# Turning the softmax maxima of a two-layer attention kernel once per group, by products in column tiles

## The edit

The maxima of both query halves of a cross group are split, turned and placed together, after the group's second unit; self groups have one unit as before. The turning is no longer four (or two) 128 x 128 bf16 transposes into a bf16 view of the bank: each 128-column block is turned by four products, each with 32 columns of neg_part as the stationary operand and the identity as the moving one, in column tiles 0, 32, 64 and 96, to an fp32 result. The order strings are rearranged (one excerpt of them is shown).

```diff
+GROUP_END = {n: i for i, n in enumerate(n for n, (u, b, g, p) in enumerate(UNITS) if p == T_KEYS[u] // TQ - 1)}
+GROUP_OF = [i for i, n in enumerate(GROUP_END) for _ in range(T_KEYS[UNITS[n][0]] // TQ)]
+END_OF = [n for n in GROUP_END for _ in range(T_KEYS[UNITS[n][0]] // TQ)]
 AT_ONCE = [END_UNIT[s] - 1 for s in SEGMENTS[:2] + SEGMENTS[-1:]]
 RING = [x for t in range(TILES) for x in [("max", t)]
-        + [("turn_max", n) for n in ((t - UNIT - 2) // UNIT,) if t % UNIT == 2 and t > UNIT and n not in AT_ONCE]
+        + [("turn_max", n) for n in ((t - UNIT - 2) // UNIT,) if t % UNIT == 2 and t > UNIT and n in GROUP_END and n not in AT_ONCE]
         + [("turn_max", n) for n in AT_ONCE if t == UNIT * n + UNIT - 1]]
...
 STREAM = [x for ring in RING for x in ([("score", ring[1], i) for i in range(products(ring[1]))] if ring[0] == "max" else [])
-          + [ring] + ([("neg", ring[1] // UNIT)] if ring[0] == "max" and ring[1] % UNIT == UNIT - 1 else [])]
+          + [ring] + ([("neg", ring[1] // UNIT)] if ring[0] == "max" and ring[1] % UNIT == UNIT - 1 and ring[1] // UNIT in GROUP_END else [])]
...
     "PE": (
-        "KKKKKKKKKKCKKKCKGKKKKGKCKGKKKKKDKKKKGKKKKKKGDGCAAAAGDAAAAKGAADAAAADAAADAAEEEEAAGAAEEEEADEAEAAEAEWEAA"
+        "KKKKKKKKKKCKKKCKGKGKKCGGKKDKKKKKCKKKGKKGDKKKKAAAAGDAAAAKGAADAAAADAAADEEAAEEAAGEEEAEAADKEAEAAEEAWEAE"
...
             def neg_split(n):
-                neg, less, zero = neg_in(neg_max, n), neg_in(neg_rest, n), neg_in(zeros, n)
-                parts = [neg_at(n, j) for j in range(3)]
+                i = GROUP_END[n]
+                neg, less, zero = [tile.rearrange("p (q s e) -> p q s e", q=QT, e=2)
+                                   for tile in (neg_max[:, i % 2, :], neg_rest[:, i % 2, :], zeros[:, :])]
+                rows = neg_part[:, i % 2, :, :, :].rearrange("p q s (e r) -> p q s e r", r=HALF)
+                parts = [rows[:, :, :, :, NEG_AT + STEP * j] for j in range(3)]
...
             def place(n):
...
-                u, b, g, qt = UNITS[n]
+                u, b, g, _ = UNITS[n]
                 i = RING_AT["turn_max", n]
-                turned_neg = ps[:, i % 2, :].bitcast(bf16)
-                q = slice(0, TQ) if u == "self" else slice(qt * P, qt * P + P)
-                width = q.stop - q.start
-                rows = q_stack[u][:, b % 2, 2 * g:2 * g + 2, q]
+                turned_neg = ps[:, i % 2, :]
+                rows = q_stack[u][:, b % 2, 2 * g:2 * g + 2, :]
...
                 nc.vector.scalar_tensor_tensor(rows, rows, keep[:, :],
-                                               turned_neg[:, 0:2 * width].rearrange("p (s q) -> p s q", s=2),
+                                               turned_neg[:, 0:2 * TQ].rearrange("p (s q) -> p s q", s=2),
                                                ALU.mult, ALU.add).then_inc(ring_done, 1)
...
             def find_max(t):
                 n, j = t // UNIT, t % UNIT
                 u, _, _, qt = UNITS[n]
-                i = RING_AT["max", t]
-                if j == 0 and n >= 2:
-
-                    dve.wait_ge(neg_parted, 4 * (n - 1))
+                i, group = RING_AT["max", t], GROUP_OF[n]
+                if j == 0 and group >= 2 and (u == "self" or qt == 0):
+
+                    dve.wait_ge(neg_parted, 4 * (group - 1))
...
             def score_t(n, kt):
...
-                    i = n // UNIT + (1 if u == "cross" and p == 0 else 0)
-                    pe.wait_ge(ring_done, RING_AT["turn_max", i] + 1)
+                    pe.wait_ge(ring_done, RING_AT["turn_max", END_OF[n // UNIT]] + 1)
...
             def turn_max(n):
-                u, _, _, p = UNITS[n]
-                i = RING_AT["turn_max", n]
-                pe.wait_ge(neg_parted, 4 * (n + 1))
+                i, group = RING_AT["turn_max", n], GROUP_END[n]
+                pe.wait_ge(neg_parted, 4 * (group + 1))
                 pe.wait_ge(ring_done, i - 1)
-                if n == 0:
+                if group == 0:
                     pe.wait_ge(ident_set, 1)
-                out = ps[:, i % 2, :].bitcast(bf16)
-                qts = range(QT) if u == "self" else [p]
                 for s in range(2):
-                    for a, qt in enumerate(qts):
-                        at = (s * len(qts) + a) * P
-                        last = nc.tensor.transpose(out[:, at:at + P], neg_part[:, n % 2, qt, s, :], ident16[:, :])
+                    for qt in range(QT):
+                        at = (s * QT + qt) * P
+                        for j in range(GROUP):
+                            cols = slice(V_WIDTH * j, V_WIDTH * j + V_WIDTH)
+                            last = mm(ps[cols, i % 2, at:at + P], neg_part[:, group % 2, qt, s, cols], ident16[:, :],
+                                      start=True, stop=True, tile_position=(0, V_WIDTH * j))
                 last.then_inc(ring_made, 1)
```

More of the change, by code:

```diff
@@ L213 @@
     "SP": (
-        "CCDCCGGDGDDGDDDDCDDDDDDGGGCCCGDDDDDDDCCGCDCCCCCCCCCCCCLYLZG"
+        "CCCCDGGGDDDDGDDCDDDDDDDGCCCGGGDDDDDDDCCCGCCCDCCCCCCCCCGLYLZ"
     ),
     "POOL": (
-        "GCADAAADAAGACAADAAACAAAAAAAAAAAAAACAACAAAAAAACAAACAAAAAAAAAA"
+        "GACDAAAADAAGCAADACAAAAAAAAACACAAAAACAACAAAAA"
     ),
     "ACT": (
-        "CCGGCGCGDCCGDGDGDDCDEEEEGEEWEEDGWEEEEGWEEEEDWGDGCDCEEGEECDEECWEGEGEEWEEEEEWEGWCGCGCEEGEEGEEEECEEGEEW"
-        "GEEEEEEGEWEGEEEEEGEWEEDGEEEEGEEWEEEEWECEEECWEECEEWEECGEEWCEEEECELECEECEEWELCEEELECEWELELEEELECEEWEEE"
@@ L222 @@
-        "EEELEEWEELEWCEEECEEWCEEEECEWECEEWCEEEELCEECLCWEELEECELLELECELEEEWEEELEELWEEEEEEEEELWEELEEEECLEEECWEE"
-        "CEEEECEEWEECLEELEEWEELEEEEEELWLCYYCCYCYCYLYZLZYYZLZLZZLLZZLYYLLYYZYYZYZZZZYZYZZ"
+        "CCGGCGCGDCCGDGDDGDDEEEGECEEWEEDGWEEEEWEEEEGDWGDGCCEEDEECGEEWDCGEEGEEWEEEEWEEWGCDGCGCEEGEEEEGECEGEEWE"
+        "EGEEEEEEGWEEGEEEGEEEWEGEEEEEGEWEEEEWECEGEEECWEECEEWEECWEECEEEEEECLCEECEEWELECELEEECEWELLEEELCEEEWEEE"
+        "EEELEEWEELECEWEEECECWEEEECWEECWEECEEEELECECLWCEELEECEELLELCELEEWEEEELEELEWEEEEEEELEWEELEEECELECEEWEE"
@@ L224 @@
+        "CEEEELCEEWEECELEEEWEELEEEEEELWLCYYCCYCCYYLYZLZYYZLLZZZLLZZLYYLLYYZYYZYZZZZYZYZZ"
     ),
     "DVE": (
[L226 to L229, removed]
@@ L230 @@
-        "LZZZZZLLYYZYZYYZZLYZZ"
+        "CCGCGGGDDAAADAAAAAAAADDAAAAAWAAADWCAAAWAAGAAWAAGAAAADACDCAAGAWACAADAAWAAAAWAAAWAAAACGAAAACAACAGAACAA"
+        "AAWAAAAAAAAAWAGAAAAAAAWAAAAGAAAAAAAWAAAAACAWAAAAWAACCAWAAAAWAACAAAAAACALAACACAWACLAALAALAAAACWAAAAAA"
+        "WAALAAAAALAAWAALACAAAAWALLCAACWAAALAWAAALCAAACAWLAAALAACLLAALLAAWAACCAACAAALAAAAAWAALAAAALAWAALLAALA"
+        "AALAAAAWLAACLAALAAAWCAACAAAAAAAWCALWLWLLCYLYCCLYYLLCLYLLZLLYZYZZYYYZYZYZLZZYYYZZYYLZLLZZZLZZYYZYYZYZ"
+        "LZYZZ"
     ),
@@ L243 @@
-        "YZZLYZYZZ"
+        "KKKKKKKKKKCKKKCKGKGKKCGGKKDKKKKKKCKKKGKKGDKKKKAAAAGDAAAAKGAADAAAADAAADEEAAEEAAGEEEAEAADKEAEAAEEAWEAE"
+        "AEAAEWGAWEAEAEEGWEEEEAWEEAEAEWEAEAEAEADAAWAAAAGWDGAACADCEAEAAEAEGCAAEEEAAECAWEAAEEAEADCAEAEEAEAWGAAA"
+        "GEEEEWAEEEAEWDEAEAEEWEAEEAEWGAAWAWAACGACCGACAEEEAEGAEEAEEGEAEAEEWAEEEAECAGEAEEAEWEAEEAEWGEAEAEWAEEEA"
+        "AEEGEAEEAEWAEEAEEGWEAEAEAEWAEEAGAEAEAAGEAEEAEAWAAEEAWEAEAAAEEEEAAWAEEAAEAEGAEAEAWAEAEEAEAGEAEAWAEAEA"
+        "WAEECEAEEEACAWCEAEEAEWAEEEAECWEAEEAEWEAEAEEWCAWEAEAEECWAEEAEECEAEAEEWAEEEAECLACCEAEEEACLEAEEAEWEAEEA"
@@ new lines @@
+        "ELWEAECLEAEACWEAEAEEWEAEAEELLEAEWAEAELEAAAEEAECAWEAAAEEAEWEAEAEEAWLEEEAEAWAEAEAEEALEAEEAAEALAWAEAEEA"
+        "EAWLEAAEEAEAWCAAEAECLAEEEAECEAEWACWEAEEAELWEAEAEECEAEEEAWCWAALWACEAEAEEWCAEEEAELEEEECAEEEAEWALACAWCE"
+        "CAEEAEWLCAEEEAELLEAEAEEWAEEEAELCALEAEEAELWAEEAEELEAEWAEEEAELEAEAWAAWEAEEEALWEAEAEELEAEWEAEALAEEEEALL"
+        "EAEWEAEAEELWAEEEAELAEEEECAWCAAEECEEEEWAEEEAECWEAELLEAEEAEWEAEACEEAEEAWEAEAEECWEAEEECEEEEAWWEEEELEEEE"
+        "LWEEEELEEEEWWLWLCYYCYLCYCLCLYCLYCYLZYZZYYLZYLYZLZYZLZYZYZLZLZYLZLZYZYLYYZLYZZYZZYZYZYZZLYZYZZ"
@@ L578, in _ @@
             pool.wait_ge(neg_set, 2)
[L580 to L590, removed]
-            def neg_split(n):
-                neg, less, zero = neg_in(neg_max, n), neg_in(neg_rest, n), neg_in(zeros, n)
-                parts = [neg_at(n, j) for j in range(3)]
+            def neg_split(n):
+                i = GROUP_END[n]
[3 more added lines that the diff above has]
+                parts = [rows[:, :, :, :, NEG_AT + STEP * j] for j in range(3)]
                 pool.wait_ge(ring_done, RING_AT["max", UNIT * n + UNIT - 1] + 1)
-                if n >= 2:
-                    pool.wait_ge(ring_made, RING_AT["turn_max", n - 2] + 1)
+                if i >= 2:
+                    pool.wait_ge(ring_made, RING_AT["turn_max", list(GROUP_END)[i - 2]] + 1)
                 nc.gpsimd.tensor_tensor(parts[0], neg, zero, ALU.add).then_inc(neg_parted, 1)
-                pool.wait_ge(neg_parted, 4 * n + 1)
+                pool.wait_ge(neg_parted, 4 * i + 1)
                 nc.gpsimd.tensor_tensor(less, neg, parts[0], ALU.subtract).then_inc(neg_parted, 1)
-                pool.wait_ge(neg_parted, 4 * n + 2)
+                pool.wait_ge(neg_parted, 4 * i + 2)
```

(22 more changed lines are left out.)

## The program it belongs to

```python
scores = jnp.einsum('bhqd,bhkd->bhqk', qh, kh) / jnp.sqrt(jnp.float32(dh))   # H = 16, dh = 8
attn = jax.nn.softmax(scores, axis=-1)
o = jnp.einsum('bhqk,bhkd->bhqd', attn, vh)
```

## Baseline

| quantity | value |
|---|---|
| device time, median of 3 (range) | 325.45 us (324.8 to 326.39) |
| profiled execution: time, span | 323.71 us, 321.9 us |
| instructions in the span | 6715 |
| TensorE busy, weight loads busy | 306.7 us (95%), 179.7 us (56%) |
| VectorE busy | 242.9 us (75%) |
| ScalarE busy | 225.1 us (70%) |
| GpSimd busy | 65.9 us (20%) |
| granted TensorE clock | 1.00 |

### Profiler output for the unedited kernel

One profiled execution on the slowest core, in us unless ns is written; L12 is line 12 of the kernel. 1 busy time (PEld: TensorE's weight loads), 2 busy tenths in 40 slices (PEclk: granted clock), 3 DMA queues, 4 the chain that ended last, 5 costly groups with the idle time before them and its releaser, 6 DMA issues.

```text
span 321.9 us, 6715 instructions
## 1 busy us (share of the span) xinstructions
PE 306.7 (95%) x2440; PEld 179.7 (56%) x2440; DVE 242.9 (75%) x501; ACT 225.1 (70%) x489; POOL 65.9 (20%) x225
## 2 busy tenths in 40 slices
PE   8889999879899999999999999999999999999996
PEld 4555455534444555555556455455555766757684
DVE  5468889769898987998897997999951647557534
ACT  3447867728778586897964886858778568569680
POOL 9024315132222122323121413221120000000000
PEclk9999999999999999999999999999999999999999
DMA  5355335185300000031000401000000000000001
GB/s 148 80 134 131 109 91 130 36 273 104 92 2 9 3 0 2 8 92 51 2 3 2 106 2 49 2 16 2 4 0 2 0 0 2 0 2 1 0 3 49
DMA packets 17025, 14.02 MB, mean 44 GB/s; under 512 B 1888, under 2 KB 16096, under 8 KB 16864
## 3 DMA queue, kind: packets, MB, share of 16 engines
q1 hardware_dynamic: 15984, 13.06, 15.0%
q10 hardware_dynamic: 1008, 0.52, 0.6%
HBM read 4.92 MB, written 0.52 MB: 17 GB/s over the span
## 4 chain that ended last, share of the span: by engine, by line
PE 76%; DVE 12%; ACT 5%; DMA 2%; issue 2%; ACTq 1%; POOL 0%; DVEq 0%; POOLq 0%
PE ps L1116 13%; PE ps L1076 8%; PE ps L1097 8%; DVE neg_max L871 6%; PE ps L1294 4%; PE ps L1286 4%; PE ps L1272 4%; PE ps L1303 3%; PE ps L1004 3%; PE ps L1236 3%; PE ps L1173 3%; PE ps L1133 2%; PE ps L997 2%; PE ps L1180 2%; PE ps L1256 2%
## 5 line engine op out<-in xcount | busy, mean ns | idle before, releaser
L871 DVE TENSOR_REDUCE neg_max<-ps 128x1 f32<-128x512 f32 (+1 forms) x192 | 125.5, 685 | 18.2 <-PE ps L1097 17.5
L694 ACT ACTIVATE probs_t<-ps 128x512 f32<-128x512 f32 x192 | 106.6, 598 | 32.9 <-PE ps L1076 31.7
L1097 PE MATMUL ps<-k_stack_cross,q_stack_cross 64*128 64x512 bf16 x128 | 41.0, 383 | 0.9 <-issue 0.5
L1076 PE MATMUL ps<-q_stack_cross,k_stack_cross 64*128 64x256 bf16 x256 | 40.6, 273 | 0.2
L600 POOL TENSOR_TENSOR neg_part<-neg_max,zeros 128x4 bf16<-128x4 f32 (+1 forms) x48 | 10.6, 221 | 140.7 <-DVE neg_max L871 140.7
L1116 PE MATMUL ps<-probs_t,v_ones_cross 128*32 128x256 f32 x512 | 34.2, 385 | 0.4 <-DVE heads L883 0.2
L1076 PEld LDWEIGHTS ps<-q_stack_cross,k_stack_cross 64*128 64x128 bf16 x256 | 14.8, 94 | 17.0 <-issue 5.7
L1097 PE MATMUL ps<-k_stack_self,q_stack_self 64*128 64x256 bf16 x128 | 21.0, 273 | 0.6 <-DVE neg_max L871 0.2
L1116 PEld LDWEIGHTS ps<-probs_t,v_ones_cross 128*32 128x32 f32 x512 | 13.7, 109 | 13.3 <-issue 5.0
L919 DVE TENSOR_REDUCE b_neg<-ps 128x1 f32<-128x512 f32 (+1 forms) x24 | 15.4, 685 | 7.1 <-PE ps L1236 7.1
L1076 PE MATMUL ps<-q_stack_self,k_stack_self 64*128 64x256 bf16 x128 | 19.6, 273 | 0.4
(11 more groups left out here) (201 smaller groups left out, 589.4 us busy)
## 6 DMA issues: line engine op xcount, KB each, us to landing
k_stack_cross<-part_pc SPq DMA_DIRECT2D x24, 128.0 KB, 2.4
weights<-w_all SPq DMA_DIRECT2D x1, 1920.0 KB, 9.8
q_stack_self<-part_ps SPq DMA_DIRECT2D x24, 64.0 KB, 2.3
q_stack_cross<-part_qs SPq DMA_DIRECT2D x24, 64.0 KB, 2.0
k_stack_self<-part_ps SPq DMA_DIRECT2D x18, 64.0 KB, 2.1
c_in<-ctx_t SPq DMA_DIRECT2D x4, 256.0 KB, 4.0
weights<-w_all SPq DMA_DIRECT2D x1, 704.0 KB, 4.2
out_t<-b_out_cross SPq DMA_DIRECT2D x4, 128.0 KB, 1.8
```

What stands on the lines that cost most here:

```text
L694: nc.scalar.activation(probs_t[:, n // UNIT % 3, n % UNIT, :, :], ps[:, 2 + n % 2, :].rearrange("p (t q) -> p t q", t=2), ACT.Exp, scale=D ...
L871: nc.vector.tensor_reduce(out, src, AX, ALU.max, negate=True).then_inc(ring_done, 1)
L1076: last = mm(ps[:, 2 + n % 2, kt * TQ:(kt + 1) * TQ], k_stack[u][half(h), b % 2, h // 2, key:key + P], q_stack[u][half(h), b % 2, h // 2, : ...
L1097: last = mm(ps[:, at % 2, i * width:(i + 1) * width], q_stack[u][half(h), b % 2, h // 2, qt * P:(qt + 1) * P], k_stack[u][half(h), b % 2, ...
```

## A guess before measuring

TensorE was taken as the limit from 30 to 240 us. TensorE's zero to 2 us of loss and VectorE's minus 1.5 to 2 us summed to about minus 1 us: 324.3 us, 320.5 to 330.0 in 8 of 10 cases.

## Measured

The kernel now needs 1.5% more time.

| | before | after |
|---|---|---|
| device time, median | 325.12 us (323.46 to 326.39) | 329.27 us (328.41 to 332.06) |
| ratio | | 1.0152, 95% interval 1.0100 to 1.0204 |
| span of the profiled execution | 321.9 us | 328.2 us |
| TensorE busy, products | 306.7 us, x2440 | 311.2 us, x2824 |
| VectorE busy | 242.9 us | 240.8 us |

What follows compares the result with a forecast made beforehand.

Steps and rivals of the forecast that it cites:

- The rearranged order adds noise either way: Whole kernel: the new order of work was expected to shift the time up or down, with no size given.
- The clock was taken as given: Stage from 30 to 240 us: TensorE was taken as the limit at a granted clock of 1.00.
- A visit streams in a quarter to a third of a microsecond, 8 to 10 us in all: Turning the maxima on TensorE: 32 visits of 16 loads and 16 products, if tiles run side by side and loads hide.
- TensorE gains nothing or loses up to 2 us: Turning on TensorE: 8 to 10 us after the change against about 8 before, saved visits included.
- VectorE's placings fall by 3.3 us, and half of it reaches the end: Placing on VectorE: 27.1 us become 23.8; with shorter waits at unit ends, minus 1.5 to 2 us at the end.
- The strongest other way: Turning on TensorE: unhidden 27 ns loads make 32 visits some 14 us instead of 8, time about 330.5 us; no chance given.

## Looking back

### Why the prediction was wrong

The prediction was 324.3 us, a little faster; measured were 329.27 against 325.12 us, slower by 1.5%. The time lies inside the range of 320.5 to 330.0 us, but on the other side, and not for the reason named as the strongest one.

- **The main cause: two idle stretches of TensorE in the start, and half the clock behind each.** In the changed kernel the queries of the first cross attention land late, so TensorE stands idle 2.3 us near 61 us, and 2.0 us near 73 us for the third context; the kernel before has 0.8 and 1.5 us there, at full clock. After each the granted clock is 0.50 for 3.4 us. Idle time and clock together are 5.4 of the 5.5 us that the changed kernel has lost when layer 0 ends its first element, out of 6.3 us at the end of the profiled executions. Shown by runs: with a second context buffer, which takes the wait near 73 us away, the changed kernel took 324.38 us; with that buffer and started in the old order, 322.18 us; the old kernel with the same buffer took 321.36 us. So of the 4.1 us between the medians 2.2 go to the order of the start and 0.8 to the new code with the later order. The other 1.1 us are a remainder, which goes to how the two kernels come through the context wait; it is less certain, as the old kernel with one buffer took 325.12 us beside the changed kernel and 323.73 us beside those three.
- **"The rearranged order adds noise either way": this step failed most.** Under the old order the new code took 326.27 us, 3 us less than with its own. The prediction looked at the stage of 30 to 240 us as one, limited by TensorE's work, and left out that its first part hangs on transfers that are just in time. The page had the signs: TensorE busy 26.9 us of 30 from 60 to 90 us, against 28.5 to 30 in the other stretches of the stage, and, within it, a chain that ran over the context's load for 4.5 us.
- **The clock was taken as given.** It stood at 1.00 in the profiled execution of before, with an idle stretch of 1.5 us. Idle stretches of 1.7 to 2.3 us in the profiled executions of the variants were each followed by 3.4 us at half the clock, which takes 1.7 us of work. The length alone does not decide it: with the second context buffer and the late queries, six of ten executions had a mean clock of 0.993 to 0.995 and four had 1.00. The old kernel has such stretches too. Of its 43 executions beside the variants, 22 had a mean clock of 1.00 and took 322.1 to 324.0 us, 13 had 0.993 to 0.995 (324.3 to 326.1 us) and 8 had 0.989 or 0.990 (326.5 to 327.9 us), where one stretch lowers the mean by 0.005 (an estimate, 1.7 of 322 us). The four of the changed kernel had 0.984 to 0.990, so two or three stretches each.
- **"A visit streams in a quarter to a third of a microsecond, 8 to 10 us in all": this held.** 16 products in column tiles took 0.34 us in the steady part; four transposes before took 0.33 at a change of shape and 0.22 without. Where the weighing followed directly, it took 0.86 instead of 1.00 us, which gives 0.14 back, so a visit nets 0.20 to 0.34 us. The prediction put the change of shape behind the transposes; in the rows it stands ahead of them. The Trainium skill says, in "TensorEngine Tiling (Array Packing)", under Key Properties, that a change of the tiling mode drains the engine while tiles of one mode work independently; the 0.14 us saved between two stages of the same shape agree.
- **"TensorE gains nothing or loses up to 2 us": this held by the medians, under the old order.** There the new code took 1.4 us more than the old one (326.27 against 324.89 us); in the executions of both whose mean clock was 1.00 it was 3.1 us (325.5 against 322.4 us). The tiles alone cost about as much: put into the old kernel and order they took 327.34 us, 2.4 us more than the old code. At the same mean clock of 0.995 it is 2.3 us more (327.3 against 325.0 us), and from the end of the first to that of the last element in layer 0, at full clock, 140.6 instead of 139.3 us. A cross visit took 0.23 us there, where two transposes without a change of shape take 0.11. Turning once per group gave about 1 us of that back.
- **"VectorE's placings fall by 3.3 us, and half of it reaches the end": the size held, the gain did not.** Placing fell from 27.1 to 23.8 us and VectorE's share of the chain from 12% to 7%, but between the first and the last element's end of layer 0 the kernels need 139.3 and 139.9 us, and with the start repaired 139.4 and 139.7. TensorE, busy 28 to 30 of every 30 us there, took up the place; minus 1.5 to 2 us was in truth nothing that can be seen. That half of the 3.3 us would reach the end did not follow from a share of 12%.
- **The strongest other way, loads of 27 ns that don't hide, did not come.** Products and loads of the turning are busy 13.0 and 7.7 us, 15 ns a load, and a visit took 0.34 us, not 0.43 and a change of shape. With the start repaired, tiles, grouping and later order together cost 0.8 us at most, and the executions of the two kernels compared there overlap (321.90 to 322.97 and 320.78 to 322.38 us).

Not tried: moving only the query copies within the rearranged order. So what makes the queries late is read from traces and not shown. The last copy is issued 1.2 us later and lands in 3.8 instead of about 2 us, and a packet of instructions that holds one DMA engine for 1.6 us lies behind it. The old code with the rearranged start has neither that packet nor the late landing, so the order of the copies is not enough to explain it.

### What to carry to other kernels

When a change comes with a new order of work, ask first which transfers are just in time in the order of before, and cost what happens if each comes a microsecond later; averages of busy time over the whole stage hide it. An idle stretch of TensorE of about 2 us cost 3.7 us and not 2 in the profiled execution here, since the clock fell behind it. So compare the granted clock by stretches of 2 us before any count of instructions, and compare executions of two kernels at the same mean clock: the old kernel alone had medians of 322.4, 325.0 and 327.1 us at 1.00, 0.995 and 0.989. And where such a wait stands, removing it can be worth more than its length: a second buffer for the context brought 2.4 us in the old kernel, which waited 1.5 us, and 4.9 us in the new one, which stood idle 2.0 us (up to 1.4 of the 4.9 us may lie between two measurements).

### What the runs showed of the hardware

The length of the slow stretch was the same, 3.4 us at a granted clock of 0.50, behind idle stretches of 1.7, 1.8, 2.0, 2.0 and 2.3 us in profiled executions. An idle stretch of 1.5 us in the profiled execution of before had none behind it, and a wait like that of 1.8 us had none in four of ten executions. Where TensorE waited 7.5 us for the context, the clock fell 1.6 us after the wait began, and where it waited 8.0 us, 3 us after; the slow time was 10.2 us in both, and 4.3 and 5.3 us of it lay behind the wait.

Products in four column tiles, with 32 columns and 128 moving columns each, came at 21 ns each: 16 took 0.34 us, the change of shape included. Four whole transposes, which turn the same four blocks, took 0.33 us with the change of shape and 0.22 us without.

Copies of 64 KB landed 2.0 us after their issue; one took 3.8 and one 3.3 us, and behind each of these two a single packet of instructions held a DMA engine for 1.6 and 1.2 us. That the packet was the reason is read from the times.
